# Scan states in PSUM, their high part on ScalarE, and the sum with W_C h in place in PSUM

### What is the reference?

```python
xp = x @ W_in_l.T
x_in, x_gate = jnp.split(xp, 2, axis=-1)
xc = conv1d_depthwise_causal(x_in, cw, taps=4) + cb
u = silu(xc)
Bu = u @ WB.T
def step(h, bu):
    h = 0.95 * h + 0.05 * bu
    return (h, h)
hs = scan(step, 0, Bu)
y = hs @ WC.T + Dv * u
y = y * silu(x_gate)
z = y @ Wo.T + x
x = (z - mean(z)) * rsqrt(var(z) + 1e-05) * g + b
```

### What does the change do?

`hs`, the output of the scan, moves from SBUF to the first half of a PSUM bank that `states_out` later fills (`hc[0][:, 0]`). The high part `hs_h` is made by ScalarE, ahead of the repeated high part, in one function; the low part stays on VectorE, now behind two taps of the convolution, and reads the states from PSUM. The sum D*u + W_C h is written over W_C h in PSUM, no longer over `u`, and the gate multiplication reads it there. TensorE's waits on the bank go from `y_taken` to `y_full`.

```diff
-        hs = sb("hs", [P, GT])
+        hs = hc[0][:, 0]
...
-                def states_twice(s):
+                def states_parts(s):
                     act.wait_ge(scanned, s + 1)
+                    if s:
+                        act.wait_ge(hc_done, PAIRS * s)
+                    nc.scalar.activation(hs_h[:], hs, ACT.Copy, scale=INP).then_inc(hs_high, 1)
                     nc.scalar.activation(hs_lh[N:2 * N], hs[0:N], ACT.Copy, scale=INP).then_inc(hs_twice, 1)
...
-                    nc.vector.scalar_tensor_tensor(u[s % UB][:, m], u[s % UB][:, m], par[:, s // G, 20 + m:21 + m],
+                    nc.vector.scalar_tensor_tensor(hc[p][:, m % 2], u[s % UB][:, m], par[:, s // G, 20 + m:21 + m],
                                                    hc[p][:, m % 2], ALU.mult, ALU.add).then_inc(y_taken, 1)
...
-                    nc.vector.tensor_tensor(u[s % UB][:, c], u[s % UB][:, c], gate[s % 2][:, c], ALU.mult
+                    nc.vector.tensor_tensor(u[s % UB][:, c], hc[p], gate[s % 2][:, c], ALU.mult
                                             ).then_inc(y_full, 1)
...
                 def states(s):
                     dve.wait_ge(bu_done, s + 1)
-                    if s:
-                        dve.wait_ge(hc_done, PAIRS * s)
-                        dve.wait_ge(hs_twice, s)
-                    nc.vector.tensor_tensor_scan(hs[:], decay[:], bu, 0.0, ALU.mult, ALU.add).then_inc(scanned, 1)
-
-                def states_high(s):
-
-                    dve.wait_ge(scanned, s + 1)
-                    nc.vector.tensor_scalar(hs_h[:], hs[:], INP, None, ALU.mult).then_inc(hs_high, 1)
+                    if s == 0:
+                        dve.wait_ge(x_ready, G)
+                    nc.vector.tensor_tensor_scan(hs, decay[:], bu, 0.0, ALU.mult, ALU.add).then_inc(scanned, 1)
 
                 def states_low(s):
                     dve.wait_ge(hs_high, s + 1)
+                    dve.wait_ge(hs_twice, s + 1)
                     nc.vector.scalar_tensor_tensor(hs_lh[0:N], hs[0:N], INP, hs_h[0:N].bitcast(F32), ALU.mult,
                                                    ALU.subtract).then_inc(hs_low, 1)
...
+                    tap(1, 0), tap(1, 1)
                     if alive(i - 1):
-                        states_high(i - 1)
                         states_low(i - 1)
-                    tap(1, 0), tap(1, 1), tap(2, 0), tap(2, 1), tap(3, 0), tap(3, 1)
+                    tap(2, 0), tap(2, 1), tap(3, 0), tap(3, 1)
...
-                            pe.wait_ge(y_taken, MC * (s - 1) + 2 * p + 2)
+                            pe.wait_ge(y_full, PAIRS * (s - 1) + p + 1)
...
                                 elif c < HC - 1:
-                                    pe.wait_ge(y_taken, MC * STEPS)
+                                    pe.wait_ge(y_full, PAIRS * STEPS)
```

More of the change, by code:

```diff
@@ L577, in layer_body @@
                     if alive(i - 1):
-                        states_twice(i - 1)
+                        states_parts(i - 1)
                     taps(1)
@@ L770, in _ @@
                 nc.scalar.activation(scal[:, 3:4], scal[:, 0:1], ACT.Exp).then_inc(temp_exp, 1)
-                states_twice(STEPS - 1)
+                states_parts(STEPS - 1)
                 take_norm(0)
@@ L1172, in _ @@
                 states(STEPS - 1)
-                states_high(STEPS - 1)
                 states_low(STEPS - 1)
```

### Where does the old version spend its time?

One profiled execution on the slowest core, in us unless ns is written; L12 is line 12 of the kernel. 1 busy time (PEld: TensorE's weight loads), 2 busy tenths in 40 slices (PEclk: granted clock), 3 DMA queues, 4 the chain that ended last, 5 costly groups with the idle time before them and its releaser, 6 DMA issues.

```text
span 417.5 us, 8437 instructions; the slowest of 8 cores (413.8 to 417.5 us)
## 1 busy us (share of the span) xinstructions
PE 341.8 (82%) x2968; PEld 314.5 (75%) x2968; DVE 370.2 (89%) x771; ACT 271.9 (65%) x674; POOL 272.8 (65%) x233
## 2 busy tenths in 40 slices
PE   0697979978798779787976969899989897997972
PEld 0687879978798779787976958687777786875861
DVE  0489998999999999999999898969898998989774
ACT  2496757747766686567744535488686859669760
POOL 7235975857866787678658559585669558566631
PEclk9999989989999999999988899979999999999896
DMA  6841230011021101100000000000000000000000
GB/s 148 236 90 52 65 100 13 18 50 40 11 65 28 50 0 52 53 25 22 30 2 2 0 0 2 1 2 2 2 2 11 3 15 2 15 0 14 15 9 31
DMA packets 8474, 13.35 MB, mean 32 GB/s; under 512 B 2032, under 2 KB 4208, under 8 KB 8432
## 3 DMA queue, kind: packets, MB, share of 16 engines
q1 hardware_dynamic: 8048, 11.76, 10.7%
q0 software_dynamic: 384, 1.05, 0.9%
HBM read 11.75 MB, written 1.05 MB: 31 GB/s over the span
## 4 chain that ended last, share of the span: by engine, by line
PE 38%; DVE 36%; issue 11%; POOL 6%; ACT 6%; DMA 2%; SPq 0%; DVEq 0%; POOLq 0%
PE bank L1220 19%; PE bank L1281 10%; DVE lmax L934 4%; DVE lsum L950 4%; DVE nmx L961 3%; POOL yl L373 3%; PE bank L1236 2%; PE bank L1252 2%; DVE u_all L942 2%; DVE gate_all L942 2%; DVE u_all L862 2%; DMA win_raw<-in_win 2%; DVE nt L921 2%; PE bank L1254 2%; DVE hs_lh L826 2%
## 5 line engine op out<-in xcount | busy, mean ns | idle before, releaser
L367 POOL TENSOR_TENSOR ul_all<-u_all,uh_all 128x512 fp32r<-128x512 f32 x32 | 47.9, 1498 | 45.0 <-ACT u_all L574 45.0
L862 DVE SCALAR_TENSOR_TENSOR u_all<-bank,par,u_all 128x254 f32<-128x254 f32 (+2 forms) x192 | 75.7, 462 | 0.1
L573 ACT ACTIVATE uh_all<-u_all 128x512 fp32r<-128x512 f32 x32 | 20.2, 632 | 53.4 <-DVE u_all L862 53.3
L1220 PE MATMUL bank<-xh,win_h 128*128 128x256 f32 x256 | 52.9, 289 | 1.4 <-ACT xh L511 1.4
L1220 PE MATMUL bank<-xl,win_h 128*128 128x256 f32 x256 | 52.5, 287 | 0.0
L1220 PE MATMUL bank<-xh,win_l 128*128 128x256 f32 x256 | 52.5, 287 | 0.0
L667 ACT ACTIVATE x_res<-bank,nmx 128x128 f32<-128x128 f32 x128 | 45.4, 391 | 5.6 <-DVE nmx L961 5.4
L373 POOL TENSOR_TENSOR yl<-u_all,yh 128x512 fp32r<-128x512 f32 x32 | 45.2, 1425 | 3.1 <-ACT yh L519 3.0
L1220 PEld LDWEIGHTS bank<-xh,win_h 128*128 128x128 f32 x256 | 40.9, 196 | 1.9 <-issue 1.8
L1252 PE MATMUL bank<-hs_h,wc_h 128*128 128x256 f32 x64 | 18.2, 314 | 29.1 <-issue 24.0
L431 POOL TENSOR_TENSOR x_res<-x_res,srec 128x512 f32<-128x512 f32 x31 | 32.4, 1057 | 14.1 <-DVE srec L966 14.1
(11 more groups left out here) (161 smaller groups left out, 1105.7 us busy)
## 6 DMA issues: line engine op xcount, KB each, us to landing
win_raw<-in_win SPq DMA_DIRECT2D x8, 512.0 KB, 7.8
wo_raw<-in_wo SPq DMA_DIRECT2D x4, 512.0 KB, 4.0
wc_raw<-in_wc SPq DMA_DIRECT2D x8, 128.0 KB
out<-zn SPq DMA_DIRECT2D x8, 128.0 KB, 1.7
wb_raw<-in_wb SPq DMA_DIRECT2D x4, 128.0 KB
protos<-in_protos SPq DMA_DIRECT2D x32, 0.2 KB
win_raw<-in_wq SPq DMA_DIRECT2D x1, 512.0 KB, 5.0
win_raw<-in_wkv SPq DMA_DIRECT2D x1, 512.0 KB
```

The costliest lines, as they stand in the source:

```text
L367: nc.gpsimd.tensor_tensor(ul[s % 2][:, c], u[s % UB][:, c], uh[s % 2][:, c].bitcast(F32), ALU.subtract).then_inc(u_low, 1)
L573: nc.scalar.activation(uh[i % 2][:, c], u[i % UB][:, c], ACT.Silu)
L862: nc.vector.scalar_tensor_tensor(dst[:, :, n:T], src[:, :, 0:T - n], par[:, k_par, 4 * m + 3 - n:4 * m + 4 - n], dst[:, :, n:T], ALU.mult, ...
L1220: last = nc.tensor.matmul(outp, l(k), r(k), start=(n == 0), stop=(n == 3 * chunks - 1))
```

### How fast was the old version?

| | |
|---|---|
| time before, median of 3 runs | 418.91 us (418.74 to 420.71) |
| span of the profiled execution, slowest core (no other time is given for this execution) | 417.5 us |
| spans of the 8 cores | 413.8 to 417.5 us |
| PE busy | 341.8 us (82%) |
| DVE busy | 370.2 us (89%) |
| ACT busy | 271.9 us (65%) |
| POOL busy | 272.8 us (65%) |
| chain that ended last | PE 38%, DVE 36%, issue 11%, POOL 6%, ACT 6%, DMA 2% |
| granted TensorE clock, core 4, 40 to 80 us / 120 to 207 us / 230 to 240 us | 0.96 / 1.00 / 0.86 |

### What did the forecast say?

It took VectorE as full before the change and TensorE, 11.73 us a step, as the limit after. From 29.1 us of gaps it took off 8 and 1.5, about 20, and took 19: 400 us, range 394 to 408.

### Did it help?

Faster: a run takes 8.1% less time than it did.

| | before | after |
|---|---|---|
| time, median of 4 runs | 419.11 us | 386.52 us |
| ratio to before, 95% interval | | 0.919 (0.915 to 0.924) |
| profiled execution, span of the slowest core | 417.5 us | 384.3 us |
| first scan to sixteenth scan ("the layers"), mean of 8 cores | 204.7 us | 173.4 us |
| sixteenth scan to the end ("the rest"), mean of 8 cores | 180.3 us | 178.4 us |

The kernel became faster by 32.6 us, 8%. One of the four runs of the kernel after took 400.46 us, with the cores of one die at a lower clock; it is in the median but not in the ratio. Nearly all of it, 31.3 us, came in the layers.

The account below looks back on a forecast made before the run.

Parts of the forecast that it names:

- the wait and its cure: In each layer step, TensorE waits 2.37 us before the W_C product for VectorE's scan, high and low parts; high part moves off VectorE.
- the gaps that would stay: Waits on TensorE in the layers: sixteen steps keep perhaps 0.5 us each, 8 us, from POOL's weight splits and PE order.
- the end of the layers: After the last step, attention now waits for the last gate, which gives back 1 to 2 us of the saving.
- the low part would take about 0.46 us from PSUM: VectorE's 64x256 low part, 2.45 us with both inputs in SBUF, falls to about 0.46 us, like the taps.
- the sums and the gate would cost what they did: On VectorE in each step, sums and gate keep their cost; VectorE loses 3.0 us, to about 10.9 us.
- TensorE would become the limit: In each layer step, TensorE's 11.73 us becomes the limit once VectorE falls to about 10.9 us.
- The new way to the W_C product: Scan, ScalarE copies of 0.56 and 0.42 us, low part 0.46 us: the gap falls from 2.37 to about 0.3 us.
- the gaps, 29.1 us, are all there is to win: TensorE's gaps ahead of the W_C product sum to 29.1 us over the span; the saving is counted from these.
- writes to PSUM, a longer chain and a lower clock: Strongest opposing case: slower PSUM writes, ScalarE chain refilling the gap, less TensorE clock, slow low part; ends near 422 us.
- The 0.86: TensorE's granted clock in the full stretch at 230 to 240 us, cited for a denser TensorE being granted less clock.

### Why was the prediction wrong in size?

The main cause of the measured outcome is this. VectorE's low part of the states (64x256) read two SBUF inputs and was held until the GpSimd operation beside it ended: it took 2.45 us where its own work is 0.42 us, and the high part, with one SBUF input, was held too: 1.03 us, where it takes 0.29 us with GpSimd idle (the first step) and 0.42 us from PSUM. The W_C product on TensorE waited for both, 2.37 us in each usual step. With the scan writing to PSUM neither is held. Three kernels show it: the move of the states to PSUM, made alone, took the kernel from 419.5 to 394.2 us; undone alone in the changed kernel, it gave 408.6 us, with the low part at 1.82 us; and with VectorE left as it was and GpSimd's 2.4 us operations cut in two, the low part fell to 1.37 us and the kernel to 404.9 us. In all kernels that keep the states in SBUF the held low part ended 0.27 to 0.29 us after the GpSimd operation, each time and on every core.

The Trainium skill, in the page "SBUF — State Buffer", section "SBUF: two separate sides", says that VectorE and GpSimd share one pair of SBUF ports under an exclusive lock, which a VectorE operation with two SBUF inputs needs when the GpSimd operation reads SBUF, and that the loser blocks for the whole instruction of the other. By that rule the low part ends only behind GpSimd's operation, and the traces agree (2.45, 1.82 and 1.37 us, all ending 0.27 to 0.29 us behind it).

The forecast had the wait and its cure right and the size wrong: it expected a saving of 19 us, and 32.6 us were measured. Two terms of its sum were mis-sized, the gaps that would stay and the end of the layers, and one was missing, TensorE's time at the lower clock. Point by point:

- **That the low part would take about 0.46 us from PSUM, as the convolution taps do.** Right: 0.40 us. The reason given, two inputs in SBUF, was half of the cause: with GpSimd idle the low part took 0.42 us from SBUF too, and what the forecast did not name is the GpSimd operation beside it.
- **That the sums and the gate would cost what they did, and VectorE fall to about 10.9 us a step.** Not quite: the sums did (0.474 us against 0.467), but VectorE fell to 10.39 us. Most of the 0.5 us between is a third held operation, the 128x2 one that adds the epsilon to the variance. It took 0.60 us in the usual step of before, 0.17 us in after, and 0.60 us again with the sum put back in SBUF. It does not show in the time: the usual step is 11.71 us with it and without it.
- **That TensorE would become the limit, with about 11.73 us a step.** Right: the step is 11.71 us, with TensorE busy 11.66.
- **The new way to the W_C product, with a gap of about 0.3 us left.** Close, and on the safe side. The two ScalarE copies from PSUM took 0.39 and 0.38 us, not 0.56 and 0.42. The way from the scan's start to the low part's end is 2.22 us, and TensorE is busy with input products and transposes just as long, so 0.05 us is left.
- **That the sixteen steps would keep 0.5 us of gap each, 8 us in all.** This step failed. Its reason was small waits left by GpSimd's weight splits and TensorE's order, with no row for their size, and it was larger even than the 0.3 us derived just before it. Measured: 3.9 us in all, 1.31 and 1.47 us in the first two steps, 0.48 in the fifteenth and 0.05 in each of the twelve between.
- **That the gaps, 29.1 us, are all there is to win.** This failed too. It was read off the gaps alone; TensorE's own time at the lower clock (1.2 GHz instead of 2.4) was not in it. On the profiled core, before had 17.1 us at that clock in the layers, after none. The windows view of two steps of before shows what one such stretch does (window, length, busy PE, weight load, DVE, ACT, POOL, then granted clock, DMA share and GB/s):

```profile
53.16:68.69 15.53, 13.16 (x98) 12.96 (x97) 14.25 (x28) 10.00 (x20) 10.59 (x9) 0.89 0.20 49
151.13:165.15 14.02, 11.65 (x98) 11.44 (x97) 13.89 (x28) 9.36 (x18) 11.14 (x9) 1.00 0.14 39
```

  The same 98 matmuls kept TensorE busy 1.51 us longer at a granted clock of 0.89, with the same gap of 2.37 us. Five units of 1.5 us (17.1 us in stretches of 3.4) make 7.5 us, and 29.1 - 3.9 + 7.5 = 32.7 us, against 33.0 us by which the fifteen periods between the scans shrank on this core (206.3 to 173.3 us). This is bookkeeping of one engine's time, not what the clock alone is worth: the step behind a slow one was shorter (12.32 us, where the same step of other layers took 13.08), so part was made up at once. With the gap filled with 18 extra matmuls the clock stayed full, but these matmuls lengthened the steps with short gaps, the layers fell by 1.9 us only and the kernel still took 419.9 us. How much of the gain the clock is worth alone stays open.
- **That writes to PSUM, a longer chain and a lower clock could take it to 422 us.** None came. The scan took 0.69 us to PSUM as to SBUF. The clock went the other way: a denser TensorE was granted more, 1.00 against 0.98 from 40 to 200 us, and the stretches at half clock followed the gaps. The 0.86 that was read as the price of a full engine belonged to a stretch that began in a wait of 3.2 us.
- **That the end of the layers would give back 1 to 2 us.** This term had the wrong sign: the part behind the sixteenth scan took 178.4 us against 180.3, 1.9 us less. What made it shorter stays open, as the cores of one kernel differ there by more (178.5 to 181.9 us in the changed kernel with the sum put back in SBUF).

A safer sum lay in the trace of the kernel before: a step there is 14.10 us and TensorE's work in it 11.73, which is 2.37 us for each of some fifteen steps, about 36 us, less what the first steps and the last keep.

What else the change holds is small or shares the same gain. The in-place sum is worth 0.6 us in the layers and at most 2.9 us in all (389.4 us without it). ScalarE's high part and the taps put ahead of the low part give the last 5 us of the layers on top of the states in PSUM (178.8 to 173.4 us, of which 0.6 is the sum's); with the states still in SBUF they and the sum were worth 10.9 us together (419.5 to 408.6). These two parts were not run apart, so how ScalarE and the order share it stays open.

### What carries over to other kernels?

A VectorE operation far longer than others of its size may be waiting, and its row counts as busy all the same, as the 2.45 us low part did here: put GpSimd's timeline beside it, and if both end together, try moving one of its SBUF inputs to PSUM or cutting the GpSimd operation, the two remedies that worked here. Forecast a loop by what bounds the step afterwards (here TensorE's 11.7 us), not by the gaps that go less an allowance. Where an engine's gaps close, look at the clock it was granted in them as well, but do not count its whole loss as gain.

### What did the runs show of the hardware that was not expected?

- The held low part ended 0.27 to 0.29 us after the GpSimd operation, less than the 0.42 us that it takes when free. The held high part ended 0.15 to 0.25 us after it, against 0.29 us when free. In one step of the kernel with the gap filled it was the high part that met the long GpSimd operation: it took 2.50 us, and the low part behind it 0.42 us.
- Holding goes both ways. GpSimd's 128x512 splits of u took 1.50 us on average before and 1.30 us after, and GpSimd's busy time fell from 272.8 to 260.9 us though its instructions are the same. With the sum back in SBUF it was 273.4 us, with the states alone back in SBUF 261.6 us. The lengths point at the gate multiplication, with both inputs in SBUF: on the profiled core the longest split took 1.95 us against 1.31 in after, about the 0.66 us of a gate multiplication more, and in one step of before the split began at 161.59 us and the gate multiplication at 161.71, took its 0.67 us, and the split 1.94 us.
- ScalarE copied 64x256 in 0.38 us from PSUM and in 0.42 us from SBUF.
- TensorE fell to half clock inside the layers of the kernel before (gaps of 2.37 us in steps of 14.03 us; 10 to 17 us per core), but not in those of the kernel with the GpSimd operations halved (1.29 us in 12.94 us), nor of the kernel with only the states moved to PSUM (0.29 us in 11.95 us). In the changed kernel with the states back in SBUF (1.46 us in 13.12 us) seven cores had it only beside the longer gaps of the second step (3.27 us) or of the fifteenth (1.9 us), and one core once more in between. The Trainium skill, in the page "TensorE: Matmul & The Clock Gate", section "Part 1: The HAM clock gate", says that the clock gate follows how busy the engine has been; the trace agrees, in that the kernel with filled gaps had none.
